# Relative-position band: second tile's products moved to the end of the job, band read back in two halves of heads, first tile's reads issued in front of the second tile's writes

**Trace summary.** One profiled execution on the slowest core, in us unless ns is written; L12 is line 12 of the kernel. 1 busy time (PEld: TensorE's weight loads), 2 busy tenths in 40 slices (PEclk: granted clock), 3 DMA queues, 4 the chain that ended last, 5 costly groups with the idle time before them and its releaser, 6 DMA issues.

```text
span 170.7 us, 3298 instructions; the slowest of 8 cores (161.9 to 170.7 us)
## 1 busy us (share of the span) xinstructions
PE 159.6 (94%) x1086; PEld 132.7 (78%) x1086; DVE 96.8 (57%) x286; ACT 83.5 (49%) x202; POOL 86.0 (50%) x123
## 2 busy tenths in 40 slices
PE   6888599999999999999999898999999889999992
PEld 6676488888888798999987775555776788999980
DVE  1569725759999676365634359456672356233321
ACT  3364446587762344667624324434656445453430
POOL 3433468969789489774432015323330104748550
PEclk9999789999999999999999997556999999999998
DMA  4799994500002800049999999200000000400001
GB/s 125 152 278 319 325 320 152 128 8 0 4 2 46 201 0 0 4 161 262 228 174 215 197 203 203 51 0 0 4 2 4 0 0 2 127 0 0 6 2 31
DMA packets 10641, 16.79 MB, mean 98 GB/s; under 512 B 712, under 2 KB 7808, under 8 KB 10496
## 3 DMA queue, kind: packets, MB, share of 16 engines
q1 hardware_dynamic: 10480, 16.47, 40.2%
q10 hardware_dynamic: 144, 0.11, 0.2%
HBM read 12.60 MB, written 3.98 MB: 97 GB/s over the span
## 4 chain that ended last, share of the span: by engine, by line
PE 70%; DMA 12%; DVE 8%; ACT 3%; issue 2%; SPq 2%; POOL 2%; DVEq 0%; POOLq 0%; ACTq 0%
PE bank L1093 18%; PE bank L1051 10%; PE bank L1052 9%; PE bank L1055 9%; PE bank L1178 8%; DMA band<-rel_rows 8%; PE bank L1197 5%; DMA band<-w_in 4%; DVE g L744 2%; PE bank L1165 2%; PE bank L1144 1%; POOL g L599 1%; PE bank L1075 1%; SPq L559 1%; ACT w_hi L851 1%
## 5 line engine op out<-in xcount | busy, mean ns | idle before, releaser
L599 POOL TENSOR_TENSOR g<-g,weight 128x256 f32<-128x256 f32 (+1 forms) x66 | 53.7, 830 | 29.8 <-DVE g L744 21.3
L1051 PE MATMUL bank<-xhi,w_hi 128*128 128x256 f32 (+1 forms) x144 | 54.6, 379 | 1.3 <-ACT xhi L856 0.7
L744 DVE TENSOR_TENSOR g<-th,bank 128x256 f32<-128x256 f32 (+1 forms) x66 | 29.3, 457 | 33.8 <-ACT th L877 32.6
L877 ACT ACTIVATE th<-bank 128x256 f32<-128x256 f32 (+1 forms) x72 | 29.6, 411 | 38.1 <-PE bank L1055 36.2
L1093 PE MATMUL bank<-g,w 128*128 128x256 f32 (+1 forms) x144 | 47.1, 415 | 0.1
L1055 PE MATMUL bank<-xlo,w_hi 128*128 128x256 f32 (+1 forms) x144 | 43.0, 299 | 0.0
L1052 PE MATMUL bank<-xhi,w_lo 128*128 128x256 f32 (+1 forms) x144 | 42.9, 298 | 0.0
L1051 PEld LDWEIGHTS bank<-xhi,w_hi 128*128 128x128 f32 x144 | 27.1, 188 | 6.4 <-DVE g L744 1.7
L1052 PEld LDWEIGHTS bank<-xhi,w_lo 128*128 128x128 f32 x144 | 27.2, 189 | 3.2 <-issue 0.4
L1055 PEld LDWEIGHTS bank<-xlo,w_hi 128*128 128x128 f32 x144 | 27.1, 188 | 0.3 <-DVE xlo L678 0.3
L1093 PEld LDWEIGHTS bank<-g,w 128*128 128x128 f32 x144 | 23.0, 191 | 1.6 <-issue 0.6
(11 more groups left out here) (110 smaller groups left out, 212.6 us busy)
## 6 DMA issues: line engine op xcount, KB each, us to landing
rel_rows<-rl SPq DMA_DIRECT2D x6, 462.0 KB, 7.0
band<-rel_rows SPq DMA_DIRECT2D x4, 462.0 KB, 12.2
band<-w_in SPq DMA_DIRECT2D x4, 384.0 KB, 10.0
weight<-shares SPq DMA_DIRECT2D x3, 512.0 KB, 5.6
sc<-pick_in SPq DMA_DIRECT2D x1, 1024.0 KB, 17.6
rel_rows<-rl SPq DMA_DIRECT2D x2, 478.0 KB, 5.4
w<-w_in SPq DMA_DIRECT2D x2, 384.0 KB, 10.3
weight<-shares SPq DMA_DIRECT2D x1, 712.0 KB, 7.1
```

Of the source, the lines that this page charges most:

```text
L599: nc.gpsimd.tensor_tensor(gc[0:m, at, 0:w], g[0:m, n % G_RING, 0:w], weight[0:m, UNITS[u][0][0], 0:w], ALU.mult).then_inc(s_gc, 1)
L744: nc.vector.tensor_tensor(to, th[0:m, n % TH_RING, 0:w], h3, ALU.mult).then_inc(s_g, 1)
L877: nc.scalar.activation(th[0:m, n % TH_RING, 0:w], bank[0:m, b1, c1:c1 + w], ACT.Silu).then_inc(s_th, 1)
L1051: mm(out, hi_w[:, cols], hi_x, start=True, stop=False)
```

**Timings so far.**

| what | value |
|---|---|
| time, median of 3 runs (lowest to highest) | 173.29 us (173.1 to 173.99) |
| the profiled execution's own time / span of its slowest core (core 2) | 172.56 / 170.7 us |
| spans of the 8 cores | 161.9 to 170.7 us |
| PE, DVE, ACT, POOL busy on core 2 | 94%, 57%, 49%, 50% |
| `rel_rows<-rl`: 6 of the 8 writes, each | 462.0 KB, 7.0 us to landing |
| `band<-rel_rows`: 4 of the 8 reads, each | 462.0 KB, 12.2 us to landing |
| band memsets on POOL, core 2 | 12, 0.72 us each, from 43.9 to 72.8 us |
| PE waiting for the DVE addition of v (L780), core 2 | 0.7 us, once |
| PE waiting for the ACT copy of `comb_rows` (L895), core 2 | 0.3 us, once |
| DVE's scores waiting on `band<-rel_rows`, cores 0, 1, 2, 3, 4, 6, 7 (core 5: no such wait) | 0.6, 1.4, 1.3, 0.3, 2.7, 2.7, 0.7 us |

**Reference program.**

```python
def _rel_pos_logits(q_pos, rel_emb):            # q_pos [L, B*H, 8], rel_emb [16, 199, 8]
    ...
    logits = jnp.einsum('lbhd,hmd->lbhm', q4, used)
    ...                                          # -1e8 outside of the 199 relative positions
    x = jnp.pad(x, ((0, 0), (0, L - 1)))
    x = x.reshape(bh, L + 1, 2 * L - 1)          # the skew: each query row shifted by one more
    return x[:, :L, L - 1:]
def _L0_attn_ref(...):                           # 16 heads of 8
    ...
    probs = jax.nn.softmax(logits + pos, axis=-1)
    ...
x = x + 0.5 * _L0_ffn_ref(_layernorm(x), ...)    # 8 experts of 352, top 2, plus a shared one of 192
x = x + _L0_attn_ref(_layernorm(x), ...)
x = x + 0.5 * _L0_ffn_ref(_layernorm(x), ...)
```

**Change tried.** The second tile's eight products go one to a round into rounds 44 to 51 (before: two to a round, rounds 42 to 45); those of the first tile, and the chain ahead of them, one round earlier. SP writes and reads tile 0, then writes and reads tile 1; each read is cut in two halves of 8 heads with a semaphore of its own, and scores wait for their half. POOL clears only what no read covers (6 memsets in place of 12). The v product of the own tokens is put ahead of the picks of k and q (before: behind the first dots). Of five single `warm` steps in job 1's last rounds one is left, and 4 in place of 9 stand ahead of the picks. The `rows` step of job 0 goes from round 5 to round 9.

```diff
-ROWS_AT = [5, 22, 5]
+ROWS_AT = [9, 22, 5]
...
+OPEN = [(qt, h, c0, c1) for qt in range(QT) for c0, c1 in ((0, (P - GROUP if WIN_AT[qt] == 0 else 0)), (QW - WIN_AT[qt], KEYS[qt][1]))
+        if c1 > c0 for h in (0, H // 2)]
...
-            steps += {0: [("v", 1), ("warm", 8, COOL_BANK)], 1: [("fill", 1)], 2: [("xb",)]}.get(g, [])
+            steps += {0: [("warm", 8, COOL_BANK)], 1: [("fill", 1)], 2: [("xb",)]}.get(g, [])
...
-        *[(13 + 2 * i, ("pick_of", i)) for i in range(NJ + 1)], (30, ("pad",)), (30, ("fill", 0)))
-    spread_out([("clear", i) for i in range(CLEAR_PARTS)], rounds, 20, 20 + 13)
-    spread_out([("clear", CLEAR_PARTS + i) for i in range(CLEAR_LATE)], rounds, 34, 34 + 2 * CLEAR_LATE)
+        *[(13 + 2 * i, ("pick_of", i)) for i in range(NJ + 1)], (28, ("pad",)), (27, ("fill", 0)))
+    put(*[(16 + 2 * i, ("clear", i)) for i in range(len(OPEN))])
...
-        (end + 2, ("scale", 2)), (end + 5, ("turned", 0)), (end + 6, ("proj", "afar")),
-        (end + 8, ("pick", "afar", 0)), (end + 8, ("pick", "afar", 1)))
-    put(*[(end + 9 + m // 2, ("piece", m)) for m in range(2 * PAIRS)])
+        (end + 2, ("scale", 2)), (end + 4, ("turned", 0)), (end + 5, ("proj", "afar")),
+        (end + 7, ("pick", "afar", 0)), (end + 7, ("pick", "afar", 1)))
+    put(*[(end + 8 + m // 2, ("piece", m)) for m in range(PAIRS)])
+    put(*[(2 * NU + DOWN_LAG - 9 + m, ("piece", PAIRS + m)) for m in range(PAIRS)])
...
-        rounds[i].append(("warm", 1, DOT_BANK, 2 * NU - 3))
+        rounds[i] += [("warm", 1, DOT_BANK, 2 * NU - 3)] if i == 2 * NU + DOWN_LAG - 1 else []
...
-    steps += [..., ("proj", "k"), ("proj", "q"), ("warm", 9, DOT_BANK)]
+    steps += [..., ("proj", "k"), ("proj", "q"), ("v", 1), ("warm", 4, DOT_BANK)]
...
-            sp.wait_ge(s_neg, len(CLEAR_AT))
+            sp.wait_ge(s_pad, 2)
+            sp.wait_ge(s_neg, len(OPEN))
             for qt in range(QT):
-                for written in s_rw[qt]:
-                    sp.wait_ge(written, 16)
-                for a in range(P // GROUP):
-                    ...
-                    sp.dma_start(dst, src).then_inc(s_sk[qt], 16)
+                write(qt)
+                read(qt)
...
+            def read(qt):
+                for part in range(SK_HALVES):
+                    h0, h1 = part * H // SK_HALVES, (part + 1) * H // SK_HALVES
+                    for written in s_rw[qt][part * NJ // SK_HALVES:(part + 1) * NJ // SK_HALVES]:
+                        sp.wait_ge(written, 16)
+                    for a in range(P // GROUP):
+                        ...
+                        sp.dma_start(dst, src).then_inc(s_sk[qt][part], 16)
...
-                nc.gpsimd.memset(band[:, CLEAR_AT[i][0]:CLEAR_AT[i][1]], NEG).then_inc(s_neg, 1)
+                qt, h, c0, c1 = OPEN[i]
+                nc.gpsimd.memset(skew[qt][:, h:h + H // 2, c0:c1], NEG).then_inc(s_neg, 1)
...
+                if h % (H // SK_HALVES) == 0:
+                    dve.wait_ge(s_sk[qt][h // (H // SK_HALVES)], 16 * (P // GROUP))
                 if h == 0:
-                    dve.wait_ge(s_sk[qt], 16 * (P // GROUP))
                     dve.wait_ge(s_fill, FILLS[qt])
```

More of the change, by code:

```diff
@@ L103 @@
 FILLS = [sum((k0 > 0) + (k0 + count < KEY_TILES[qt] * P) for qt, (k0, count) in enumerate(KEYS[:n + 1])) for n in range(QT)]
[L105 to L109, removed]
+SK_HALVES = 2
 VW = 32
@@ L262, in all_steps @@
         steps += [("add", 1, t), ("stat", n, t), ("variance", n), ("rsqrt", n)]
-    steps += [("warm", 12, DOT_BANK), ("scale", 3), ("scale", 4), ("turned", 1), ("warm", 4, DOT_BANK), ("proj", "k"), ("proj", "q"), ("warm", 9, DOT_BANK)]
+    steps += [("warm", 12, DOT_BANK), ("scale", 3), ("scale", 4), ("turned", 1), ("warm", 4, DOT_BANK), ("proj", "k"), ("proj", "q"), ("v", 1), ("warm", 4, DOT_BANK)]
     steps += [("pick", what, half) for half in range(2) for what in ("k", "q")]
@@ L420, in build_program @@
         s_r, s_rl = sem("s_r"), [sem("s_rl_scalar"), sem("s_rl_vector")]
-        s_rw = [[sem(f"s_rw{qt}_{j}") for j in range(NJ)] for qt in range(QT)]; s_sk = [sem(f"s_sk{qt}") for qt in range(QT)]
+        s_rw = [[sem(f"s_rw{qt}_{j}") for j in range(NJ)] for qt in range(QT)]; s_sk = [[sem(f"s_sk{qt}_{part}") for part in range(SK_HALVES)] for qt in range(QT)]
         s_s, s_sc, s_t, s_pT, s_pv = (sem(f"s_{n}") for n in ("s", "sc", "t", "pT", "pv"))
@@ L540, in _, with write @@
             shares(1)
-            sp.wait_ge(s_pad, 2)
-            for qt in range(QT):
+            def write(qt):
                 for j in range(NJ):
@@ L548, in _ @@
                     sp.dma_start(dst, rl[:, c0:c1]).then_inc(s_rw[qt][j], 16)
-            sp.wait_ge(s_neg, len(CLEAR_AT))
-            for qt in range(QT):
-                for written in s_rw[qt]:
-                    sp.wait_ge(written, 16)
-                for a in range(P // GROUP):
[L554 to L558, removed]
-                    sp.dma_start(dst, src).then_inc(s_sk[qt], 16)
+            def read(qt):
[4 more added lines that the diff above has]
+                    for a in range(P // GROUP):
+                        c0 = max(GROUP * a, WIN_AT[qt])
+                        width = GROUP * a + QW - c0
+                        src = bass.AP(scratch.tensor, scratch.offset + qt * QS + GROUP * a * (ROW + 1) + GROUP - 1 + c0 - GROUP * a + h0 * HP,
+                                      [[ROW, GROUP], [HP, h1 - h0], [1, width]])
+                        dst = skew[qt][GROUP * a:GROUP * (a + 1), h0:h1, c0 - WIN_AT[qt]:c0 - WIN_AT[qt] + width]
+                        sp.dma_start(dst, src).then_inc(s_sk[qt][part], 16)
+            sp.wait_ge(s_pad, 2)
+            sp.wait_ge(s_neg, len(OPEN))
+            for qt in range(QT):
+                write(qt)
+                read(qt)
             shares(2)
```

**Predicted.** The prediction took job 1's end as bound by TensorE and attention's first score by the band. From 173.3 us it took 2 for waits and 2.5 for the clock: about 168.8 us, range 165.2 to 172.0.

**Outcome.** New time over old: 0.958, so faster.

The changed kernel takes 164.82 us, median of 4 runs (164.17 to 165.66); the kernel before took 173.19 us beside it (171.02 to 173.99). The ratio is 0.958, 95% interval 0.944 to 0.972: faster. Timed again beside another set of runs, the changed kernel took 165.30 us and the kernel before 169.0 us, ratio 0.982 (0.972 to 0.992). The kernel before spreads widely, 166.1 to 174.2 us over all comparisons. Ratios are taken over each kernel's faster executions alone, and by that rule the profiled execution of the kernel before (172.56 us) is one of its slower ones. The two ratios differ by the kernel before: in the first set its fastest execution took 171.0 us, in the second 167.2, while the changed kernel took nearly the same in both.

The account below looks back on a forecast made before the run.

Parts of the forecast that it names:

- the band wait: First score of attention: waits for band reads issued behind all eight writes; would go on every core, up to 1.3 us.
- the half clock behind it: Slowest core, 103 to 118 us: TensorE clock granted at 0.68 then 0.50, beginning just behind the band wait.
- the first tile's reads being issued about 7 us earlier: SP's transfers: tile 0's reads go ahead of tile 1's transfers and land well before 99 us.
- The second tile: Tile 1's band: last write near 89 us, two half reads landed by about 104 us, needed near 112.
- Products moved: Moved products cost the same wherever they stand, and stand in for the warm transposes taken out; no size given.
- the earlier v product: Ahead of the picks: first turns no longer wait 0.7 us for v; about 0.2 us comes back as later picks.
- the moved rows step: Round 5: moving the rows step takes about 0.4 us out of TensorE's stall.
- the clock's 5 us: Core 2's excess from the halved stretch, some 5 us; about half counted, 2.5 us, as one core may still meet it.
- The strongest way to the other side: Before attention: TensorE idles in drained rounds, half clock starts earlier and lasts longer, about 175.5 us; chance of slower 0.06.

Follow-up runs that it names:

- small moves alone: Kernel before with only v product ahead of the picks, 4 in place of 9 warm transposes there, rows step at round 9: 168.70 us, ratio 0.990.

**Why the prediction was right in its direction and undersized.**

The main cause of the outcome: no score of attention waits any more for the band, the skewed relative-position logits that come back from HBM. So TensorE is not starved there, and no core falls to half clock (a granted clock near 0.50) in attention. On the core that had set the time, first to last score went from 24.7 to 19.2 us. In the changed kernel two parts together bring this: the first tile's reads go ahead of the second tile's writes, and the reads are cut into halves of heads, each with its own semaphore, so that the second tile can stand behind them.

- **The path.** The forecast said that the slowest core is bound by the band wait and by the half clock behind it. The traces agree. Adding a wait to the changed kernel's first score, with all transfers left alone, took it from 165.3 to 174.4 us and brought the half clock to all eight cores. The Trainium skill, page "TensorE: Matmul & The Clock Gate", section "HAM oscillation — how this bites in real kernels", tells of a kernel whose waits for DMAs put the array back to the lower clock each time; the windows here agree, with a granted clock of 0.50 for 15 us behind a wait of 5.0 us.
- **What removes the wait.** The forecast put it on the first tile's reads being issued about 7 us earlier, ahead of the second tile's transfers. On core 2 they were issued 8.4 us earlier (76.9 against 85.3 us), and over all cores the first tile had landed 7.2 to 9.0 us before its first score. But this alone is no gain. With only the order changed the kernel took 172.3 us against 168.5 of the kernel before: the wait moved to the second tile's first score, 3.2 to 4.6 us on every core, since its writes now landed behind the first tile's reads. With all of the change but whole reads it took 171.7 us, again with waits at the second tile. In the new order, then, the halves are needed.
- **What the order is worth.** It is not the only way. With all eight writes ahead of all reads as before, but halved reads, the first tile's chain one round earlier and the second tile's products early, the kernel took 165.5 us, as the whole change did (165.3). Whole tiles landed there 0.8 us or more ahead of their first scores on every core. So the halves' own semaphores did not decide it. The chain one round earlier had given the transfers 1.1 us more room, against waits of 0.3 to 1.9 us in the kernel before, and the forecast gave that part no value of its own. How much of this gain is the earlier chain and how much the smaller reads stays open.
- **The second tile.** The forecast had its last write near 89 us, its two half reads landed by about 104 us and needed near 112. On core 2 the last write was issued by 89.0 us but landed at 101.0; the halves landed at 105.2 and 110.0 us and were needed at 106.1 and 111.6. On seven of the eight cores the second half landed 0.9 to 3.9 us after the tile's first score, which a wait for the whole tile would have paid. So this step was wrong by 1 to 6 us in its landings and 6 in the need. That no core waited rests, on those seven, on each score waiting for its half alone.
- **Products moved.** The forecast said that they cost the same wherever they stand: with them early, and the four warm transposes back, the kernel takes 165.5 us, within the noise of 165.3.
- **The small waits.** The forecast gave 0.5 us net to the earlier v product and 0.4 us to the moved rows step. Together, with the fewer warm transposes, they gave a ratio of 0.990 (0.985 to 0.996), about 1.6 us with 0.7 to 2.6 as the interval on 167 us. The sign is shown. On cores at full clock and without a wait, first to last score is 19.6 us with the addition of v among the scores and 19.2 without, 0.4 us; the rows step by itself is not shown.
- **The sum.** Here the term failed that counted only half of the clock's 5 us, 2.5, because one core in eight might still meet the half clock. In the profiled executions of the five kernels with halves and no added wait (40 cores) none did in attention. The whole stretch was worth 5.0 us on core 2: 5.4 us from first to last score, less the 0.4 us that go with v. That core also had a lower clock from 16 to 40 us, about 2.4 us by its marks, which the forecast did not count. That the changed kernel's profiled execution had no such core was partly luck: timed again, it had one with a granted clock of 0.83 in its first 20 us. The moved rows step may have a share. With that step in its old place 9 of 24 profiled cores show a granted clock under 1.00 in their first 40 us, with it moved 9 of 56; this is argued, not shown. Forecast 168.8, measured 164.8 us, 0.4 under the low end of the range of 165.2 to 172.0.
- **How much is the change's own.** 8.4 us is the difference beside the slowest set of runs of the kernel before. Beside another set it is 3.7 us (165.3 against 169.0). The kernel before varies with the number and length of falls, here on single cores of both dies (cores 0, 2 and 6); the changed one stayed between 164.2 and 166.1 us in eight runs. Of 37 timed executions of the kernel before 34 took over 167.2 us, of 27 of kernels with halves and no added wait one did. The strongest way to the other side, less filling work letting TensorE idle ahead of attention, was not seen.

Left open: the smaller clears on GpSimd and the first tile's chain one round earlier came with every kernel that had halves, and neither was tried alone. The clears did not hold up the reads: in the kernel before the last began at 72.8 us, and SP issued its reads at 85.3, 0.2 us behind its last write. Whether a given core falls behind a short wait was not settled either: a wait of 0.6 us was followed by a fall in the kernel before, and one of 2.3 us was not with whole reads.

**What to carry to other kernels.**

Where a consumer waits for a bulk transfer, look at every stage that uses the same queue before reordering it: putting one tile's reads in front of the other's writes only moved the wait (172.3 us), and together with reads cut in two, a semaphore for each half, it removed it on both tiles (165.3 us). Before crediting the smaller wait, compare when the data landed with when it was needed: in the old order the whole tile had landed in time, and a start 1.1 us earlier may have been enough. Price a short wait at the head of a stretch of small matmuls not by its own length but by the clock that may follow: some 5 us here behind 1.3 us. On eight cores, read every core, since the time is set by the one that fell.

**What the runs showed of the hardware.**

- A fall of the granted clock does not need an empty TensorE. In the kernel before, core 2 was counted busy for 5.33 of the 6 us from 97 to 103, filled in part with transposes, and stood at 0.68 and then 0.50 from 103 to 118 us.
- A wait is not a switch but raises the odds. Falls in attention in the profiled execution, cores of eight: kernel before 3 (waits 0.3 to 2.7 us, one core none), small moves alone 1 (0.6 to 1.9, three cores none), whole reads 6 (1.2 to 4.5), order alone 8 (3.2 to 4.6), added wait 8 (1.3 to 5.9), halves without an added wait 0 of 40 cores. Every wait of 3.0 us or more was followed by one.
- Writes issued right behind 1.4 MB of reads on the same queue landed late: on the eight cores of the kernel with only the order changed the last write landed 12.2 to 13.3 us after its issue, in the kernel before, with no reads in front, 8.2 to 9.2 us. With whole reads and the second tile's products late, where the last write was issued some 6 us behind the reads, it took 7.0 to 9.5 us.
